# Layer-norm rows of the last stage computed by ScalarE (ACT) in place of VectorE (DVE) in a graph and feed-forward kernel

### Which function is being tuned?

```python
x = x + out @ W_up                         # end of the attention layer
m = mean(x); v = var(x)                    # per node
xn = (x - m) / sqrt(v + 1e-5)
def fp4_linear(x, w):                      # blocks of 16, 8 levels and a sign
    return quant_dequant(x) @ quant_dequant(w).T
h = silu(fp4_linear(xn, w_gate)) * fp4_linear(xn, w_up)   # 352 hidden
x = x + fp4_linear(h, w_down)
```

### Which lines change?

The row operation of the normalisation, one DVE instruction of (x - mean) * inverse deviation, becomes two ACT instructions: x plus a negated mean, then times the inverse deviation. A small POOL instruction makes the negated mean. The moments are taken by DVE in the step in which the tile's attention sum is made (offset 3 in place of 2), and ACT makes the rows in that step too. DVE quantises them in the next step. In ACT's list the new piece stands after the copy of the attention mean and ahead of the copies of the hidden tile.

```diff
@@ -1499,6 +1499,11 @@
         first = Quantiser("node_quantiser", nc, sb, sem, D)
 
         norm.normal_ready = first.done
+        away = sb("last_minus_mean", [P, 2])
+        minus_one = sb("minus_one", [P, 1])
+        away_ready = sem("last_minus_mean_ready")
+        centres = sem("last_centred")
+        plain_awaited = sem("last_normal_awaited")
         second = Quantiser("hidden_quantiser", nc, sb, sem, FF)
         gate = sb("last_gate", [P, 2, FF])
         hidden = sb("last_hidden", [P, 2, FF])
@@ -1530,7 +1535,8 @@
         @block.gpsimd
         def _(pool):
             nc.gpsimd.memset(norm.power[:], -0.5).then_inc(norm.power_ready, 1)
-            pool.wait_ge(norm.power_ready, 1)
+            nc.gpsimd.memset(minus_one[:], -1.0).then_inc(norm.power_ready, 1)
+            pool.wait_ge(norm.power_ready, 2)
             pool.wait_ge(divided, 2)
 
             def make_mean(t, j, r):
@@ -1539,7 +1545,12 @@
                 nc.gpsimd.tensor_tensor(mean[:, j:j + 1, :, :], total[:, bass.ds(t, 1), :, 0:HW],
                                         spread(inverse[:, bass.ds(t, 1), :], 3, HW), ALU.mult).then_inc(means, 1)
 
-            pipeline(pool, NT, [(3, make_mean), (2, lambda t, j, r: norm.gpsimd(pool, t, j))])
+            def negate(t, j, r):
+                pool.wait_ge(norm.moments_ready, t + 1)
+                after(pool, norm.plain_ready, t - 1)
+                nc.gpsimd.tensor_tensor(away[:, j:j + 1], norm.moments[:, j, 0:1], minus_one[:], ALU.mult).then_inc(away_ready, 1)
+
+            pipeline(pool, NT, [(3, make_mean), (3, negate), (3, lambda t, j, r: norm.gpsimd(pool, t, j))])
 
         @block.vector
         def _(dve):
@@ -1552,10 +1563,15 @@
                 tile = c.x[:, bass.ds(t, 1), :]
                 nc.vector.tensor_tensor(tile, tile, attended_ps[:].unsqueeze(1), ALU.add).then_inc(attended, 1)
 
-            def normalise(t, j, r):
+            def measure(t, j, r):
                 dve.wait_ge(attended, t + 1)
                 dve.sem_inc(norm.stats_awaited, 1)
-                norm.vector(dve, t, j, quantised=first)
+                norm.vector(dve, t, j, rows=False)
+
+            def quantise(t, j, r):
+                dve.wait_ge(norm.plain_ready, t + 1)
+                dve.sem_inc(plain_awaited, 1)
+                first.vector(dve, t, norm.normal[:, j, :], norm.normal[:, j, :])
 
             def make_hidden(t, j, r):
 
@@ -1573,7 +1589,7 @@
                     tile = c.x[:, bass.ds(t, 1), half * HALF:(half + 1) * HALF]
                     nc.vector.tensor_tensor(tile, tile, result_ps[:, half:half + 1, :], ALU.add).then_inc(summed, 1)
 
-            pipeline(dve, NT, [(0, make_hidden), (3, add_attended), (2, normalise), (-1, add_result)])
+            pipeline(dve, NT, [(0, make_hidden), (3, add_attended), (3, measure), (2, quantise), (-1, add_result)])
 
         @block.scalar
         def _(act):
@@ -1595,7 +1611,17 @@
                     ins = nc.scalar.copy(hidden_turned[0:rows, j, b, :], result_ps[0:rows, 0, b * P:(b + 1) * P])
                 ins.then_inc(taken, 1)
 
-            pipeline(act, NT, [(0, squash), (3, take_mean), (-1, take_hidden), (1, lambda t, j, r: norm.scalar(act, t, j))])
+            def normalise(t, j, r):
+                act.wait_ge(away_ready, t + 1)
+                after(act, norm.turned, 2 * (t - 1))
+                nc.scalar.activation(norm.normal[:, j:j + 1, :], c.x[:, bass.ds(t, 1), :], ACT.Identity,
+                                     bias=away[:, j:j + 1]).then_inc(centres, 1)
+                act.wait_ge(centres, t + 1)
+                act.wait_ge(norm.inverse_ready, t + 1)
+                act.sem_inc(plain_awaited, 1)
+                nc.scalar.mul(norm.normal[:, j, :], norm.normal[:, j, :], norm.inverse[:, j, 0:1]).then_inc(norm.plain_ready, 1)
+
+            pipeline(act, NT, [(0, squash), (3, take_mean), (3, normalise), (-1, take_hidden), (1, lambda t, j, r: norm.scalar(act, t, j))])
 
         @block.tensor
         def _(pe):
```

### What did one profiled run look like?

The page is one execution under the profiler, slowest core; times in us unless marked ns, Lnnn a source line. Parts: engine busy times, 40 slices in busy tenths (PEclk is TensorE's granted clock), DMA queues, the critical chain, the costliest instruction groups (busy, mean ns, idle before and its releaser), DMA issues. The chain is left out here.

```text
span 1954.4 us, 24178 instructions
## 1 busy us (share of the span) xinstructions
PE 1454.1 (74%) x6464; PEld 830.9 (43%) x6465; DVE 1110.3 (57%) x2595; ACT 445.9 (23%) x1359; POOL 865.0 (44%) x981
## 2 busy tenths in 40 slices
PE   0021110888999849999999486799999999869998
PEld 0011110333355524444444265566666666535554
DVE  8955350777333301112111286788989889659895
ACT  0010100110000000000000121467666666601010
POOL 0678776000211026666661142777777777200000
PEclk9999999999999869999999798899999999789999
DMA  8021111000200076656640321221122224020001
GB/s 331 16 65 28 25 28 14 1 1 1 109 1 1 0 296 209 236 197 218 232 157 22 97 78 45 59 61 57 54 56 56 58 55 54 12 110 11 22 33 41
DMA packets 66428, 153.66 MB, mean 79 GB/s; under 512 B 20793, under 2 KB 32048, under 8 KB 66230
## 3 DMA queue, kind: packets, MB, share of 16 engines
q0 software_dynamic: 28160, 58.99, 12.2%
q1 hardware_dynamic: 21414, 62.74, 8.9%
q10 hardware_dynamic: 16784, 31.07, 4.5%
HBM read 117.24 MB, written 35.16 MB: 78 GB/s over the span
## 5 line engine op out<-in xcount | busy, mean ns | idle before, releaser
L642 POOL DMA_INDIRECT chunk_rows<-chunk_row,chunk_address x160 | 211.3, 1320 | 104.1 <-issue 104.1
L903 PE MATMUL hidden_ps<-ixing_and_expert_weights,token_turned 128*128 x544 | 238.2, 596 | 0.2
L1226 POOL DMA_INDIRECT left_of_edge<-left_rows,gather_index x200 | 192.9, 965 | 86.7 <-issue 47.2
L862 POOL DMA_INDIRECT edge_rows<-edge_row,source_i x160 | 189.4, 1184 | 48.8 <-issue 48.8
L1329 ACT ACTIVATE edge_value<-left_of_edge,edge_value 128x64 f32<-128x64 f32 x800 | 195.8, 336 | 0.1
L274 PE MATMUL mix_product<-chunk_source,chunk_member 128*128 128x256 f32 x376 | 130.4, 434 | 79.0 <-DVE chunk_source L260 70.2
L977 DVE TENSOR_TENSOR expert_hidden<-hidden_ps,expert_bias 128x512 f32<-128x512 f32 x17 | 11.8, 691 | 259.1 <-PE hidden_ps L903 259.1
L903 PEld LDWEIGHTS hidden_ps<-ixing_and_expert_weights,token_turned 128*128 128x128 f32 x544 | 102.7, 191 | 123.9 <-issue 123.9
L724 PE MATMUL node_product<-mix,ixing_and_expert_weights 128*128 128x512 f32 x320 | 140.4, 598 | 1.9 <-PEq L97 1.9
L1261 DVE TENSOR_REDUCE slot_best<-score_spread_ps 128x4 f32<-128x512 f32 x200 | 136.8, 685 | 5.9 <-PE score_spread_ps L1386 5.7
L1401 PE MATMUL message_ps<-left_of_edge,ident 128*128 128x256 f32 x400 | 125.0, 396 | 0.0
(11 more groups left out here) (319 smaller groups left out, 2468.0 us busy)
## 6 DMA issues: line engine op xcount, KB each, us to landing
ixing_and_expert_weights<-in_L_ffn_w SPq DMA_DIRECT2D x8, 4096.0 KB, 16.2
expert_weight<-in_L_ffn_w POOLq DMA_DIRECT2D x8, 2048.0 KB, 8.9
token_rows<-zeros ACTq DMA_DIRECT2D x17, 512.0 KB, 15.9
slot_token<-token_rows ACTq DMA_DIRECT2D x17, 512.0 KB, 3.7
expert_rows<-expert_result ACTq DMA_DIRECT2D x17, 512.0 KB, 2.8
x_nodes<-in_x SPq DMA_DIRECT2D x9, 512.0 KB
out<-x_nodes SPq DMA_DIRECT2D x9, 512.0 KB
expert_bias<-in_L_ffn_b SPq DMA_DIRECT2D x8, 512.0 KB, 18.2
```

The costliest lines, as they stand in the source:

```text
L642: pool.indirect_dma_start(out=chunk_rows, out_offset=bass.IndirectOffsetOnAxis(ap=chunk_address[:, j:j + 1], axis=0), in_=chunk_row[:, j, ...
L862: pool.indirect_dma_start(out=edge_rows, in_=c.edge_row[:, j, :], in_offset=None, out_offset=bass.IndirectOffsetOnAxis(ap=c.edge_address[: ...
L903: ins = pe.matmul(hidden_ps[:, j, cols], token_turned[:, j, k, :], weight1[:, buffer, k, cols], start=(k == 0), stop=(k == KT - 1))
L1226: pool.indirect_dma_start(out=left[:, j, k, :], out_offset=None, in_=left_rows, in_offset=bass.IndirectOffsetOnAxis(ap=index[:, j, k:k + 1 ...
```

### How fast was the old version?

| what | value |
| --- | --- |
| time, median of 3 runs (lowest to highest) | 1954.28 us (1953.42 to 1955.34) |
| the profiled execution: its time, its span | 1956.16 us, 1954.4 us |
| PE, DVE, ACT, POOL busy in the span | 74%, 57%, 23%, 44% |
| PE busy in the 25 us from 1830 to 1855 us | 24.93 us |
| DVE and ACT busy in the same 25 us | 23.19 us and 2.40 us |
| POOL busy in the same 25 us | 1.13 us |

### Did it help?

The edit cost 3.5% of the run time.

| kernel | median us (lowest to highest) | ratio to before, 95% interval |
| --- | --- | --- |
| before | 1954.81 (1953.42 to 1956.19) | 1 |
| changed | 2023.48 (2020.06 to 2024.49) | 1.0348 (1.033 to 1.0366) |

The change costs 68.7 us. The profiled execution of the changed kernel took 2020.06 us, with a span of 2018.3 us. Its last stage, from the first DVE instruction to the end of the span, takes 306.1 us (2018.3 - 1712.21) against 239.1 us (1954.4 - 1715.28) before: 67.0 us, so the loss lies in the stage that was changed. Ahead of it, where the code is the same, this execution of the changed kernel was 3.1 us shorter.

What follows compares the result with a forecast made beforehand. PE was taken to set the pace. Six steps at 8.9 us (53 us), some 10 us for two earlier steps, less about 4.4 us in the drain, gave about +58 us: 2011 us, 8 times in 10 within 1992 to 2028.

Steps and rivals of the forecast that it cites:

- the side: Whole kernel: the change makes it slower, by about 58 us; chance of slower 0.93, within 0.2% 0.03, faster 0.04.
- The main cause: In ACT's order: copies of hidden tile g-1, needed by PE, stand behind a piece waiting for tile g+3's late moments.
- PE bounds the stage: Middle of the changed stage: PE sets the pace, busy 24.93 us of 25, against 23.19 for DVE.
- the DVE operation taken away was mostly hidden: In the changed stage: the row operation leaving DVE, about 1 us a tile, was mostly hidden.
- the 1946 us: Strongest opposite case: ACT passes land in time, two 3 us DVE waits and their slow stretches vanish; chance of faster 0.04.
- A gap of 7.2 us in each of six steps: Ahead of the down projection: PE idles 7.2 us a tile, the projection starting near 1831.9 in place of 1824.73.
- The lower clock behind each gap: PE's work after each of six gaps: about 1.7 us a tile added for a lower clock.
- The first two steps: Two steps before the six: the copy of the first normalised tiles waits too, some 10 us together.
- The drain gives back 4.4 us: End of the stage: PE's 2.71 us wait on DVE and the slow stretch behind it go, about 4.4 us back.

### Why was the prediction right on the side and low in two of its terms?

**The main cause: the new piece waits in ACT's instruction order ahead of copies that PE needs.** Made on ACT ahead of the hidden copies, the rows of tile g+3 wait for moments that DVE makes late in the same step. With only the order on ACT turned round, rows last, the kernel took 1947.80 us against 2023.48 for the change, and 1955.66 for the kernel before in the same session (ratio 0.9966, interval 0.9952 to 0.998). With the piece in its place but one tile behind, so that its moments were ready, it took 1949.99 us. With the wait alone, and the rows back on DVE, it took 2003.72 us. So the late wait is the cause: it alone makes 48 of the 68 us. The work of ACT adds to the loss when it stands behind that wait; with the piece one tile behind PE waited for it once, 2.15 us near the end of the stage.

The Trainium skill, "Trainium Architecture — The Big Picture", section "Inside one NeuronCore", says that each engine has its own instruction stream and that the streams meet only at semaphores. The trace agrees: ACT stood for 8.74 us at one semaphore while the input of its next piece lay ready.

**PE bounds the stage and the DVE operation taken away was mostly hidden: held.** PE was busy 24.93 of 25 us in the middle. With the late wait out of the way the period in the middle stayed at 20.1 us a tile, as before. The two variants without it took 7.9 and 5.7 us less than the kernel before, and so came near the 1946 us that the prediction named for passes that land in time. In the trace of the one with the rows last the stage is 5.5 us shorter: 4.2 and 4.5 us come from two other places, where PE had waited 2.86 and 2.71 us for DVE and had run slowly behind the wait, 1.7 us from a faster gate product of tile 0, and the first steps lose 4.9 us.

**A gap of 7.2 us in each of six steps: held.** The delay of the projection against the transposes grew from 0.87 us to 7.98 us in the mean of six, so by 7.1 us. Two errors inside it partly offset one another: the negation was put at 0.55 us, like the other small POOL operation, and took 0.19; a pass of ACT was put at 1.05 us, from the copy of 512 columns, and took 1.15. The Trainium skill, "ScalarE: Activation LUTs", section "What ACT_TABLE_LOAD costs", puts an activation with a pointer for its bias at about 280 ns and 0.833 ns a column. From that page's figures an estimate for 1024 columns is 1133 ns; the trace has 1148 ns, so it agrees.

**The lower clock behind each gap: right in kind, too small.** It was put at 1.7 us, from a projection of 6.17 us and the transposes before it, behind a gap of 2.71 us. Behind the gaps of 7 us the projection took 7.85 us in the mean, so the term is 2.5 us a tile and 15 us over six tiles, not 10. In one of them the granted clock was 1.00 ahead of the gap, 0.50 behind it and 1.00 in the last 2 us. With the gap filled by matmuls whose product is not used, down to about 1 us of idleness, the projections took 5.42 us at a clock of 1.00 and the kernel 2006.21 us, 17.3 us less. The Trainium skill, "TensorE: Matmul & The Clock Gate", section "What's actually happening", knows two levels, 1.2 and 2.4 GHz, set by how busy the engine has recently been; the windows read here show these two, and the filled gap agrees.

**The first two steps, put at 10 us together: the step that failed most, 16 us measured.** Only the copies of the first normalised tiles were thought to wait. They did, with gaps of 5.61 and 7.18 us in place of 0.82 and 0.73: 11.2 us more. The rest was put at nothing. The change put a second engine in the same bind: POOL now takes the negation and the inverse deviation of a tile in the step in which it makes that tile's attention mean, where the inverse deviation was a step later. So in the first steps the next attention mean stands behind a wait for DVE. In the kernel before POOL made two means one behind the other (POOL timeline):

```profile
1716.06 1.18 POOL L1539 TENSOR_TENSOR attention_mean<-weighted_total,inverse_denominator 128x256 f32<-128x256 f32 x2 [0.73 <-DVE inverse_denominator L1548]
```

In the changed one the second came 14 us after the first:

```profile
1713.00 0.61 POOL L1545 TENSOR_TENSOR attention_mean<-weighted_total,inverse_denominator 128x256 f32<-128x256 f32 x1 [0.70 <-DVE inverse_denominator L1559]
1726.29 0.19 POOL L1551 TENSOR_TENSOR last_minus_mean<-last_moments,minus_one 128x1 f32<-128x1 f32 x1 [12.68 <-DVE last_moments L348]
1726.48 0.57 POOL L381 TENSOR_TENSOR last_inverse_deviation<-last_variance_eps,last_minus_half 128x1 f32<-128x1 f32 x1
1727.03 0.60 POOL L1545 TENSOR_TENSOR attention_mean<-weighted_total,inverse_denominator 128x256 f32<-128x256 f32 x1
```

With ACT's order put right the first gate product was still 4.9 us later from the start of the stage than before (37.52 against 32.65 us), and with the rows one tile behind 4.7 us. That these are POOL's is read from the trace of the changed kernel, where PE waits 4.59 and 4.50 us for POOL's second and third attention mean, against one such wait of 4.29 us before; no run changed POOL's order alone.

**The drain gives back 4.4 us: held, and one such gain was not counted.** From tile 7 to the end the stage is 4.5 us shorter. A like wait of PE for DVE in the middle of the kernel before, 2.86 us with a slow stretch behind it, went as well and took about 4 us off the six steps. That these gains need the row operation to leave DVE is not shown: with the rows back on DVE, the moments still a step early and ACT only waiting, the end of the stage was 4.1 us shorter too, at 60.3 us.

The sum: 9.3 + 6.75 + 55.4 - 4.5 = 67.0 us between the two traces, against 58 predicted. The 9 us between lie in the first steps (+6) and the clock (+5, and 1.8 us more for the slow gate product of tile 1), less the 4 us of the uncounted gain. The terms of the prediction add up to 59.0 us (6 x 8.9 + 10 - 4.4), which gives 2013 us; the 58 and the 2011 that it states are a little below its own sum.

### What carries over to other kernels?

Before work is moved to an engine that is mostly idle, look at what stands behind it in that engine's order, and at when its input is ready: an idle engine has time to give, but a piece that waits for a late input holds back every piece behind it. If the piece is needed only a step later, put it last in the list, or take it one tile behind; here either turned a loss of 3.5% into a gain of 0.3%. Price an idle gap of PE as the gap and the slow matmuls behind it, and look at every engine whose pieces change their step, the small ones too.

### What did the runs show of the hardware?

- The slow stretch did not grow in step with the gap: behind gaps of 4.46 to 4.90 us the projections took 7.94 us in the mean of six, behind gaps of 6.70 to 7.16 us 7.85 us, and without a gap 5.32 us.
- One matmul call of 512 columns in this 32-bit type shows as two matmuls in the trace, 30 for 15 calls, 0.43 us each at the full clock.
- Work for nothing kept PE's clock up: with fourteen such matmuls in each of six gaps the granted clock stayed at 1.00 in all six projections, and the kernel took 17.3 us less, 14.2 of it in the six steps with the gaps.
- Subtracting and scaling with ACT between the sigmoids brought no further table load: one load of 1.28 us stands in the stage before and after.
